# Third attention: its first mask, keys, values and queries ahead of the gated stage's last turning back and residual

## What was changed

The turning back of the gated stage's last pair and its addition to `x` move into the third attention. TensorE now does the first keys, values and queries of that attention and then the eight transposes; VectorE clears the value tiles, builds the first mask, adds the value bias, splits keys and queries, and then adds the last residual. The transposes of the last pair go to banks 4 and 7 (they went to 6 and 7), the first values to bank 0 (they went to 4). `res_done` is sent after the addition as before, so what GpSimd and the load queue do behind it comes after the moved addition. TensorE and VectorE wait for other signals at the start of the attention: `Ff.g2` and `Ff.p2` of the last pair.

```diff
+DOWN_BANKS = ((6, 7),) * (PAIRS - 1) + ((4, 7),)
...
+        def gated_residual(i):
+            for h in range(2):
+                dve.wait_ge(Ff.out, i * 2 + (h + 1))
+                residual(i, h, bank[DOWN_BANKS[i][h]][:, :])
+            dve.drain().then_inc(res_done, 1)
+
         def attention(L):                                    # VectorE
...
-            dve.wait_ge(res_done, 4 * ph + 1)
+            if L is L3X:
+                dve.wait_ge(Ff.p2, PAIRS * HT)
+            else:
+                dve.wait_ge(res_done, 4 * ph + 1)
...
             def value_rows(k):
                 dve.wait_ge(s.vp, L.c0 + k + 1)
-                ps = bank[7 if k else 4][0:SK, :].rearrange("p (b n) -> p b n", b=2)
+                ps = bank[7 if k else 0 if L is L3X else 4][0:SK, :].rearrange("p (b n) -> p b n", b=2)
...
             def padded_keys(j, part):
                 if j >= 2 and part == 0:
                     dve.wait_ge(s.sc, L.u0 + (j - 1) * n)
+                if L is L3X and j == 0 and part == 0:
+                    dve.wait_ge(Ff.down, PAIRS * K2)
...
                     padded_keys(i + 1, u - 1)
                     low_queries(i + 1, u - 1)
+                if L is L3X and step == 2 - n:
+                    gated_residual(PAIRS - 1)
                 if ahead:
                     for m in range(L.tiles(u - 1), L.tiles(u)):
                         maxima(i + 1, m)
...
                 if i >= 1:
-                    down_residual(i - 1)
+                    gated_residual(i - 1)
...
-            down_residual(PAIRS - 1)
...
+        def turn_down(i):                                    # TensorE
+            pe.wait_ge(xT_ready, 4 * 5 + 2 + i)
+            pe.wait_ge(Ff.yT, (i + 1) * K2)
+            for h in range(2):
+                for t in (2 * h, 2 * h + 1):
+                    for c in range(K2):
+                        last = pe.transpose(bank[DOWN_BANKS[i][h]][:, (t % 2) * D + c * 128:(t % 2) * D + c * 128 + 128],
+                                            yT[:, c, tok(t)], ident[:])
+                last.then_inc(Ff.out, 1)
...
-                        ps = bank[7 if k else 4]
+                        ps = bank[7 if k else 0 if L is L3X else 4]
...
-            pe.wait_ge(res_done, 4 * ph + 1)
+            if L is L3X:
+                pe.wait_ge(Ff.g2, PAIRS * HT)
+            else:
+                pe.wait_ge(res_done, 4 * ph + 1)
...
             keys(0)
             values_in(0)
+            if L is L3X:
+                pe.wait_ge(Ff.yT, PAIRS * K2)
+                for f in range(K2):
+                    queries(0, f)
+                turn_down(PAIRS - 1)
...
-                if ahead and u in (0, 1):
+                if ahead and u in (0, 1) and not (L is L3X and i < 0):
                     queries(i + 1, u)
...
             def all_pairs(short):
...
                     second(i, short)
-                turn_down(PAIRS - 1)
```

More of the change, by code:

```diff
@@ L1342, in _ @@
         if phases > 5:
[L1344 to L1348, removed]
             for i in range(PAIRS):
@@ L2222, in _ @@
             long = pe.value_load(longw[0:1, 0:1])
[L2224 to L2232, removed]
             def all_pairs(short):
```

## What the kernel has to compute

```python
# sixth: gated stage
_tlin = lambda x, w, s: jnp.einsum('bsi,oi->bso', x, w) * s
h = silu(_tlin(x, w1_w, w1_s)) * _tlin(x, w2_w, w2_s)
h = gelu(_tlin(h, h1_w, h1_s)); h = gelu(_tlin(h, h2_w, h2_s))
x = x_old + _tlin(h, w3_w, w3_s)
# seventh: third attention, 32 heads of 8, keys and values from the context (8 x 120 x 256)
qp, kp, vp = (layernorm(x), ctx, ctx) @ Wqkv + bqkv
scores = jnp.where(key_padding_mask | attn_mask, NEG, qp @ kp / sqrt(8))
x = x + (softmax(scores) @ vp) @ Wo + bo
# eighth: softmax gate over 8 experts, the best one's feed-forward part, added
```

## Baseline

| | |
|---|---|
| time, median of 3 runs | 1603.61 us (1602.55 to 1604.75) |
| the profiled execution: time | 1603.7 us |
| the profiled execution: span | 1602.0 us, granted TensorE clock 0.962 |
| TensorE matmul busy | 1444.1 us (90%) |
| TensorE weight loads busy | 1084.3 us (68%) |
| VectorE busy | 1084.5 us (68%) |
| ScalarE busy | 774.6 us (48%) |
| GpSimd busy | 129.1 us (8%) |
| chain that ended last | TensorE 57%, VectorE 18%, issue 11%, VectorE's queue 6%, ScalarE 6% |

### Profiler output for the unedited kernel

One profiled execution on the slowest core, in us unless ns is written; L12 is line 12 of the kernel. 1 busy time (PEld: TensorE's weight loads), 2 busy tenths in 40 slices (PEclk: granted clock), 3 DMA queues, 4 the chain that ended last, 5 costly groups with the idle time before them and its releaser, 6 DMA issues.

```text
span 1602.0 us, 26932 instructions
## 1 busy us (share of the span) xinstructions
PE 1444.1 (90%) x9949; PEld 1084.3 (68%) x9949; DVE 1084.5 (68%) x2390; ACT 774.6 (48%) x1336; POOL 129.1 (8%) x184
## 2 busy tenths in 40 slices
PE   6999999868887997789898999999997899989898
PEld 5666666647774443467786787878783677778787
DVE  4456565678887776677766546463737888897765
ACT  2212111257774665367763222222213777788776
POOL 1000000000000000010100000000001110101435
PEclk9999999989998999799998999999999999999899
DMA  9462202140000000000004920000000000004122
GB/s 325 151 233 79 79 1 79 63 152 14 14 2 1 1 1 1 12 14 14 14 2 162 341 85 0 1 1 0 1 33 7 7 2 8 8 2 133 47 84 82
DMA packets 59120, 90.29 MB, mean 56 GB/s; under 512 B 11199, under 2 KB 50621, under 8 KB 58686
## 3 DMA queue, kind: packets, MB, share of 16 engines
q1 hardware_dynamic: 56238, 72.14, 13.8%
q10 hardware_dynamic: 544, 12.16, 2.2%
q0 software_dynamic: 2208, 4.27, 0.8%
HBM read 65.09 MB, written 36.82 MB: 64 GB/s over the span
## 4 chain that ended last, share of the span: by engine, by line
PE 57%; DVE 18%; issue 11%; DVEq 6%; ACT 6%; ACTq 1%; POOL 0%; POOLq 0%; DMA 0%
PE bank L2172 8%; PE bank L2173 8%; PE bank L1782 7%; PE bank L1760 7%; DVE MB L1026 3%; DVE plo L1044 3%; PE bank L1936 3%; PE bank L1989 2%; PE bank L1688 2%; PE bank L1907 2%; PE bank L1833 2%; PE bank L1909 1%; PE bank L1869 1%; PE bank L1941 1%; PE bank L1940 1%
## 5 line engine op out<-in xcount | busy, mean ns | idle before, releaser
L1044 DVE TENSOR_TENSOR plo<-e,phi 120x512 f16<-120x512 f32 x256 | 179.8, 708 | 46.6 <-ACT phi L1525 42.7
L1519 ACT ACTIVATE e<-bank 120x512 f32<-120x512 f32 x256 | 150.6, 588 | 50.2 <-PE bank L1941 38.3
L1525 ACT ACTIVATE phi<-e 120x512 f16<-120x512 f32 x256 | 161.3, 630 | 8.8
L1026 DVE TENSOR_REDUCE MB<-bank 128x4 bf16<-128x480 f32 x256 | 155.8, 647 | 13.4 <-PE bank L1909 10.0
L1421 ACT ACTIVATE act<-bank,bin 127x512 f32<-127x512 f32 x64 | 43.1, 686 | 167.3 <-DVE dec L796 163.2
L573 POOL TENSOR_TENSOR veps<-mv,ceps 128x4 f32<-128x4 f32 x32 | 8.8, 276 | 1329.7 <-DVEq L686 1198.0
L1760 PE MATMUL bank<-xT,winT 128*127 128x512 f32 (+1 forms) x256 | 114.6, 593 | 1.3 <-ACTq L1392 1.3
L1782 PE MATMUL bank<-woutT,msk 128*128 128x256 f32 (+1 forms) x512 | 115.2, 379 | 0.0
L715 DVE TENSOR_SCALAR high<-raw 128x512 int32<-128x512 int32 x96 | 41.0, 427 | 108.0 <-ACT raw L1669 60.8
L1782 PEld LDWEIGHTS bank<-woutT,msk 128*128 128x128 f32 (+1 forms) x512 | 96.9, 190 | 15.4
L2172 PE MATMUL bank<-hah,h1w 128*128 128x512 f32 x256 | 101.3, 396 | 3.3 <-DVE hal L718 3.3
(11 more groups left out here) (309 smaller groups left out, 3593.2 us busy)
## 6 DMA issues: line engine op xcount, KB each, us to landing
copy_routed<-zeros SPq DMA_DIRECT2D x1, 18744.0 KB, 70.5
seen<-in_h1T SPq DMA_DIRECT2D x8, 512.0 KB, 7.3
seen<-in_h2T SPq DMA_DIRECT2D x8, 512.0 KB, 5.4
h1w<-copy_h1T SPq DMA_DIRECT2D x1, 4096.0 KB, 16.5
h2w<-copy_h2T SPq DMA_DIRECT2D x1, 4096.0 KB, 14.1
jx<-copy_routed SPq DMA_DIRECT2D x30, 132.0 KB, 2.1
ctxp<-in_ctxT SPq DMA_DIRECT2D x13, 240.0 KB, 2.8
m<-in_mask SPq DMA_DIRECT2D x9, 240.0 KB, 2.8
```

What stands on the lines that cost most here:

```text
L1026: dve.tensor_reduce(MB[:, t, h0 // 8, SK + h0 % 8:SK + h0 % 8 + 4], b[:, 0:4 * SK].rearrange("p (h k) -> p h k", h=4), AX.X, ALU.max).then ...
L1044: dve.tensor_tensor(plo[:, g % 3, :], e32[:, g % 3, :], phi[:, g % 3, :], ALU.subtract).then_inc(s.lo, 1)
L1519: act.activation(e32[:, g % 3, :], bank[2 + g % 3][0:SK, :], ACT.Exp).then_inc(s.exp, 1)
L1525: act.activation(phi[:, g % 3, :], e32[:, g % 3, :], ACT.Copy).then_inc(s.phi, 1)
```

## On the chip

The edit hardly moved the run time (-0.27%).

The changed kernel took 1600.55 us, median of 20 runs (1599.07 to 1605.81), against 1604.53 us (1602.55 to 1608.74, 20 runs) for the kernel before on the same chips. The ratio is 0.9973, 95% interval 0.9966 to 0.998: 4.3 us faster (3.2 to 5.5); the two medians differ by 4.0 us. The profiled execution took 1601.57 us, its span is 1599.8 us at a granted TensorE clock of 0.96; that is 2.2 us less span than before.

What follows compares the result with a forecast made beforehand. The prediction took VectorE to set the order where the change acts. A shift of -3.75 us plus about 0.2 us gave -3.5 us, so 1600.1 us was forecast, range 1598.0 to 1602.6.

Steps and rivals of the forecast that it cites:

- The order of the holds: Start of the third attention: clearing and mask leave VectorE's path, keys and values follow the last gated matmul; values read 3.75 us earlier.
- Nothing added up to the first approximate scores: VectorE from the value read to the first approximate scores: nothing is added to its 9.1 us; scores start near 1219.2.
- The step out of the branch around the gated stage: TensorE's step, which the old wait could hide; about 0.2 us together with what of the residual shows.
- The moved residual hides: VectorE before the first maximum: most of the residual's 1.28 us hides, as slow matmuls hold the first five maxima.
- The shift should carry to the end: From the first approximate scores to the kernel's end: no work vanishes, so the 3.75 us shift should carry through.
- the strongest way to be slower: Later GpSimd work meets the maxima, or TensorE's clock returns later: 6 us more than the gain lost, 1607 us; slower 0.07.
- The sum: Whole kernel: -3.75 us plus about 0.2 for visible residual and TensorE's step out of the branch, giving -3.5 us.

## Afterwards

### Why the prediction was right, and where it was incomplete

**The order of the holds: right.** The prediction said that VectorE adds the last residual, clears the value tiles and builds the mask before it reads the values, that the same residual holds TensorE's keys and values, and that with both out of the way only the values' product would start VectorE's long run. Measured from the start of the last gated matmul, VectorE read the values at 9.30 us before and at 5.40 us after the change, 3.90 us sooner; the prediction had 3.75. (It put the values at 1210.1 us; its own terms, 1204.8 and 5.2 us, add up to 1210.0.) This is the main cause of the faster time. It needs both halves: with VectorE's mask moved alone the kernel stood at 0.9996 (0.9984 to 1.0008) and its first approximate scores came 0.61 us sooner; with TensorE's hold taken away alone it stood at 0.9997 (0.9984 to 1.0009), and they came at 18.40 us, as before (18.41 us). Together they came 3.89 us sooner, and the kernel stood at 0.9973 (0.9966 to 0.998).

**Nothing added up to the first approximate scores: right.** From the value read to the first approximate scores VectorE took 9.12 us after the change and 9.11 us before. The step out of the branch around the gated stage, for which the prediction allowed a part of 0.2 us, cost nothing that shows: the keys followed the last gated matmul by 0.23 us.

**The moved residual hides: right.** Its 1.28 us stood in front of the first maximum, but TensorE's first approximate matmuls ran at half the clock in both kernels. The first maximum started 1.29 us behind its matmul, against 1.00 us before, and the first five then took 3.22 us instead of 3.86 us. The first cast behind them came 4.23 us sooner, more than the scores ahead of them. Part of the 0.34 us more can be the clock: the matmuls were back at 0.37 us each some 3 us behind the first of them, and some 4 us before the change. In one trace with GpSimd's addition held back it took 4.8 us, and there the cast still came 3.87 us sooner. The windows, TensorE alone, columns: stretch, length, busy (count), granted clock, DMA share, GB/s; first before, then changed:

```profile
1222.00:1228.00 6.00, 5.04 (x16) 0.58 0.00 0
```

```profile
1218.00:1222.00 4.00, 3.70 (x12) 0.59 0.06 7
1222.00:1228.00 6.00, 2.41 (x12) 1.00 0.17 43
1228.00:1232.00 4.00, 4.00 (x13) 0.57 0.00 0
```

**"The shift should carry to the end": wrong as a step.** The prediction put the meeting of GpSimd's later work with VectorE at nothing in its sum. It named it only as the strongest way to be slower, on the maxima, and for 6 us, which no row of it shows. It did happen, elsewhere and for less. GpSimd's first work in this attention waits for the moved residual, so its bias addition of 2.34 us fell from the mask onto the casts of the value tile. Two casts took 2.17 us instead of 0.49 us; with the addition held until the value tile was split they took 0.49 us again. Meanwhile TensorE waited 3.59 us (1.70 us before); soon after it began again its granted clock fell, to 0.57 for 1228 to 1232, and in the second trace of the changed kernel the same came behind 3.64 us. In both traces with the addition held back it waited under 2 us there and kept its clock. The lower clock cost little: the 21 maxima behind the split took 11.95 us before and 12.13 us with the change.

```profile
1229.76 11.95 DVE L1026 TENSOR_REDUCE MB<-bank 128x4 bf16<-128x480 f32 x21 [0.47 <-issue]
```

```profile
1226.45 12.13 DVE L1038 TENSOR_REDUCE MB<-bank 128x4 bf16<-128x480 f32 x21 [0.47 <-issue]
```

Of the 4.23 us saved, 2.54 us were left when these maxima began, and 1.88 us at the first low part of the exponentials (2.39 us by the second traces of both kernels). At the end of the span two traces of each kernel give 397.4 and 398.1 us before, 396.0 and 395.8 us after: 1.9 us. With VectorE's or TensorE's half alone it was 397.4 and 398.6 us.

The same addition had lain on the mask before (GpSimd, the kernel before):

```profile
1211.43 2.36 POOL L591 TENSOR_TENSOR x<-x,boB 128x1024 f32<-128x1024 f32 x1 [0.19 <-issue]
```

The mask's four writes took 3.11 us with GpSimd at work and 0.86 us without. With TensorE's hold taken away alone, the residual still stood in front of the mask and the addition lay on it, and VectorE read the values as late as before, though TensorE had made them sooner. From the rows this is, as an estimate, mostly GpSimd's doing: without the 2.25 us the values would have been read about 1.7 us sooner there, when TensorE had just made them. No run took the addition away from the mask alone.

The Trainium skill, "SBUF — State Buffer", section "SBUF: two separate sides", describes one port pair, needed by GpSimd and by some of VectorE's instructions, that is not shared out: whichever holds it first has it for its whole instruction, and the other blocks. The trace agrees: the addition ran from 1222.38 to 1224.72, the first of the two casts began at 1222.90 and took 1.97 us, to 1224.87, and both were over at 1225.07. The first cast alone (VectorE, 1222.8 to 1224.7):

```profile
1222.90 1.97 DVE L1047 CAST V_even<-v 120x256 f16<-120x256 f32 x1
```

**The size: inside the range, but in part by luck.** The sum was -3.5 us, all of it from the shift; the times say -4.3 us (3.2 to 5.5). The traces show about 1.9 us behind the stage, less than the lower end of that interval. So the shift lost about half on the way, which the sum did not have, and something that it did not have either made up for it. A part of this lies ahead of the change. The spans of the four traces differ by 3.3 us on average, 1.4 us of it before the last gated matmul starts. One place is at about 862 us, 340 us ahead of the change: from the first gated matmul to the last, three of the eight traces took 342.9 us, with first matmuls of 0.63 us, and the other five 341.2 to 341.5 us, with first matmuls of 0.40 us. The kernel before had 0.63 us and then 0.39 us, the kernel with GpSimd held back 0.40 us and then 0.63 us, the changed kernel 0.40 us twice; so this comes with the execution. Two traces a kernel cannot average such steps away, nor can they exclude that the kernel has a share in them: the last gated matmul started at 1201.3 to 1204.6 us in the four traces with the whole change and at 1203.3 to 1207.1 us in the four without it. Another part may be long executions: 13 of all 68 timed runs of the kernel before took over 1607 us and none of the 32 of the changed kernel, though the medians of these runs, 1604.40 and 1600.70 us, still lie 3.7 us apart. Where the rest of the timed saving lies stays open.

### What to carry to other kernels

When two engines stand behind one signal at a stage's end, look for what each could do without it, and move both: here either half alone was worth 0.6 us or nothing, and both together 3.9 us at the next hand-over. Then ask what the late signal also released, and onto which instructions that work now falls: GpSimd's 2.34 us addition, moved from a mask where it held up the values by some 0.6 us to casts where it held up everything behind them, gave back 1.7 us directly. For a change of some microseconds in a long kernel, compare distances from a fixed instruction just ahead of it; the spans of two traces of one kernel differed by up to 4.8 us (1594.0 and 1598.8 us).

### What was unexpected of the hardware

VectorE's copies and masks between SBUF tiles were stretched to about the end of a GpSimd addition of 128x1024 (two casts 0.49 to 2.17 us, four mask writes 0.86 to 3.11 us). It is one instruction that waits and not all that run slower: the first cast took 1.97 us, and the second was over 0.20 us behind it. The maxima, read from PSUM, kept their pace under the same addition: 0.57 us each with the addition laid on them.

One kernel's executions differ where their work does not: TensorE's first gated matmuls ran at 0.63 us with the granted clock at 0.50 in one execution and at 0.40 us with it at full speed in another, by whether the clock rose from 1.2 to 2.4 GHz before or after they began. The engine had been waiting between the eight-matmul groups of the attention's last projection (0.85 us between two of them), in both.
